# Post-norm decoder, token-id layer: quantisation steps one to a tile, scaled by ScalarE, normalisation behind tangent and square, and the last rows of the layer before it handled apart

### What is the reference?

```python
x = _layernorm(x + sublayer(x), axis=-1)   # (x - mean) / sqrt(var + eps)

# FP8 quantisation of ctx_2048 (the fifth sublayer's weight)
amax = jnp.max(jnp.abs(x))
scale = FP8_E4M3_MAX / jnp.maximum(amax, EPS)
q = jnp.clip(x * scale, -FP8_E4M3_MAX, FP8_E4M3_MAX).astype(jnp.float8_e4m3fn)
```

### Which lines change?

- Stage B, ScalarE: tangent and square of tile n come before the normalisation of tile n-2.
- Stage B, quantisation: five steps a block of the context tensor become three slots. ScalarE multiplies a block (128x2048) by the scale; VectorE takes exponent and step size in one slot, the minimum and the addition in the second, the subtraction in the third. Each iteration from 6 on has one slot; the search for the largest value moves from iterations 0 to 3 to iterations 1 to 4, and the scale from iteration 4 to 5.
- Stage A: the third batch's rows are no longer normalised by VectorE. VectorE takes their moments; GpSimd makes the inverse deviation and the shift, and ScalarE normalises them. The last batch's rows have a semaphore of their own.
- Stage A, ScalarE: the first two input gates of a batch come before the square roots instead of behind them.

```diff
--- before.py
+++ after.py
...
@@ -275,9 +276,9 @@
             sp.dma_start(xrow_last[:], d["x"][bass.ds((B - 1) * S, S), :].rearrange("(t p) n -> p t n", p=P)).then_inc(xr_last_in, 16)
             sp.dma_start(w_b, d["ctxT"].rearrange("e (k p) f -> p e k f", p=P)).then_inc(w_b_in, 16)
             store_rows(2)
-            for t in range(4 * B - 4, 4 * B):
-                sp.wait_ge(x1_ready, t + 1)
-                sp.dma_start(x1[t * P:(t + 1) * P, :], xrow_last[:, t - 4 * B + 4, :]).then_inc(out_done, 16)
+            for t in range(4):
+                sp.wait_ge(x1_last_ready, t + 1)
+                sp.dma_start(x1[bass.ds(((B - 1) * 4 + t) * P, P), :], xrow_last[:, t, :]).then_inc(out_done, 16)
             sp.wait_ge(zeroed, 16)
             sp.wait_ge(row_ready, 1)
             sp.wait_ge(ident_in, 16)
...
@@ -304,8 +305,13 @@
             for c in range(T):
                 pool.indirect_dma_start(table, bass.IndirectOffsetOnAxis(ap=slot[:, c:c + 1], axis=0),
                                         myself[:, c:c + 1], None).then_inc(scattered, 16)
-            for b in range(B):
-                inverse_deviations(b)
+            inverse_deviations(0)
+            inverse_deviations(1)
+            pool.wait_ge(vars_done, B - 1)
+            nc.gpsimd.tensor_tensor(rstd_before[:], mv_before[:, :, 1], power[:], ALU.pow).then_inc(rstd_done, 1)
+            pool.wait_ge(rstd_done, B - 1)
+            nc.gpsimd.tensor_tensor(shift[:], mv_before[:, :, 0], rstd_before[:], ALU.mult).then_inc(shift_done, 1)
+            inverse_deviations(B - 1)
 
         @block.scalar
         def _(act):
...
@@ -356,8 +362,8 @@
                     nc.scalar.activation(beta[:, m, :], a[:, m, :], ACT.Exp, scale=minus_twice_rate[:, m:m + 1])
                     nc.scalar.activation(a[:, m, :], a[:, m, :], ACT.Tanh, scale=rate[:, m:m + 1]).then_inc(a_ready, 1)
 
-            def input_gates(b):
-                for m in range(KH):
+            def input_gates(b, first, after):
+                for m in range(first, after):
                     act.wait_ge(tile_done, I_done(b, m))
                     nc.scalar.activation(z_of[b][:, m, :], ps[:, (I_at(b) + m) % 8, :], ACT.Tanh, scale=0.5,
                                          bias=half_b[:, m:m + 1]).then_inc(act_took, 1)
...
@@ -398,13 +405,18 @@
                     high_x(b + 1)
                 decays(b, 0, 3)
                 decays(b, 3, KH)
+                input_gates(b, 0, 2)
                 roots(b)
-                input_gates(b)
+                input_gates(b, 2, KH)
                 if b < B - 1:
                     right(b + 1)
             act.wait_ge(w_b_in, 16)
             for e in range(EXPERTS_B):
                 nc.scalar.copy(flat(w_b_hi[:, e]), flat(w_b[:, e])).then_inc(w_b_hi_ready, 1)
+            act.wait_ge(shift_done, 1)
+            for t in range(4):
+                nc.scalar.activation(xrow[:, t, :], xrow[:, t, :], ACT.Identity, bias=shift[:, t:t + 1],
+                                     scale=rstd_before[:, t:t + 1]).then_inc(x1_ready, 1)
 
         @block.tensor
         def _(pe):
...
@@ -675,6 +687,17 @@
                     dve.wait_ge(bo_in, 16)
                 steps.after(nc.vector.tensor_tensor(x_of[b][:], x_of[b][:], bo[:].unsqueeze(1).to_broadcast([P, KD, D]), ALU.add))
 
+            def rows_before_last():
+                for t in range(4):
+                    dve.wait_ge(tile_done, O_done(B - 2, t))
+                    nc.vector.tensor_tensor(xrow[:, t, :], ps[:, (O_at(B - 2) + t) % 8, :], xrow[:, t, :],
+                                            ALU.add).then_inc(dve_took, 1)
+                    dve.wait_ge(dve_took, (B - 2) * 4 + (t + 1))
+                    steps.after(nc.vector.bn_stats(stats[:, t, :], xrow[:, t, :]))
+                    steps.after(nc.vector.bn_aggr(mv_before[:, t, :], stats[:, t, :]))
+                nc.vector.tensor_scalar(mv_before[:, :, 0], mv_before[:, :, 0], -1.0, None, ALU.mult)
+                nc.vector.tensor_scalar(mv_before[:, :, 1], mv_before[:, :, 1], EPS, None, ALU.add).then_inc(vars_done, 1)
+
             def normed_rows(b):
                 rows = x_of[b]
                 for first, after, n in groups_of(b):
...
@@ -689,7 +712,7 @@
                     dve.wait_ge(rstd_done, n)
                     for t in range(first, after):
                         nc.vector.tensor_scalar(rows[:, t, :], rows[:, t, :], mv[:, t, 0:1], rstd[:, t:t + 1],
-                                                ALU.subtract, ALU.mult).then_inc(x1_ready, 1)
+                                                ALU.subtract, ALU.mult).then_inc(x1_ready if b < B - 1 else x1_last_ready, 1)
 
             rates()
             low_weights(wa_lo, wa, wa_hi, wa_hi_ready, wa_lo_ready)
...
@@ -726,7 +749,7 @@
             variances(3)
             recurrence(3)
             low_w_b()
-            normed_rows(2)
+            rows_before_last()
             normed_rows(3)
             steps.restart()
 EXPERTS_B = 4
...
@@ -773,11 +796,12 @@
         c_in, c_stored = [sem(f"c_in{b}") for b in range(B)], sem("stored_c")
         c_seen, c_amax_ready, c_amax_turned, c_amax_read, c_ready = (
             sem(n) for n in ("c_seen", "c_amax_ready", "c_amax_turned", "c_amax_read", "c_ready"))
-        OPS, FIRST_QUANT, LAST_QUANT = 5, B + 1, TILES_B
-
-        def parts_of_c(n):
-
-            return [divmod(i, OPS) for i in range(OPS * B) if FIRST_QUANT + i * (LAST_QUANT - FIRST_QUANT) // (OPS * B) == n]
+        c_scale_ready, c_scaled = sem("c_scale_ready"), sem("c_scaled")
+        FIRST_QUANT = B + 2
+
+        def part_of_c(n):
+
+            return divmod(n - FIRST_QUANT, 3)
         block = ctx.enter_context(nc.Block(no_gpsimd_drain=True))
 
         @block.sync
...
@@ -862,16 +886,23 @@
                 nc.scalar.activation(y[n % AHEAD][:], res[n % AHEAD][:], ACT.Identity, bias=shift[:, n:n + 1],
                                      scale=rstd[:, n:n + 1]).then_inc(y_ready, 1)
 
+            def scale_c(b):
+                act.wait_ge(c_scale_ready, 1)
+                nc.scalar.activation(c[:, b], c[:, b], ACT.Copy, scale=c_scale[:]).then_inc(c_scaled, 1)
+
             high_x(0)
             for n in range(TILES_B + 1):
                 if n + 1 < TILES_B:
                     high_x(n + 1)
                 if n >= 1:
                     high_h(n - 1)
+                if n < TILES_B:
+                    squares(n)
                 if n >= 2:
                     normalise(n - 2)
-                if n < TILES_B:
-                    squares(n)
+                b, part = part_of_c(n + 1)
+                if n + 1 >= FIRST_QUANT and b < B and part == 0:
+                    scale_c(b)
             normalise(TILES_B - 1)
 
         @block.tensor
...
@@ -917,12 +948,12 @@
 
             def turn_amax():
                 pe.wait_ge(c_amax_ready, 1)
-                pe.wait_ge(sum_ready, B - 2)
-                nc.tensor.transpose(ps[:, 6 + (B - 1) % 2, 0:P], c_amax_wide[:], ident[:]).then_inc(c_amax_turned, 1)
+                pe.wait_ge(sum_ready, B - 1)
+                nc.tensor.transpose(ps[:, 6 + B % 2, 0:P], c_amax_wide[:], ident[:]).then_inc(c_amax_turned, 1)
 
             def second_product(n, e):
                 pe.wait_ge(h_hi_ready, n + 1)
-                if n == B - 1:
+                if n == B:
                     pe.wait_ge(c_amax_read, 1)
                 if n >= 2:
 
...
@@ -937,7 +968,7 @@
                     turn_x(n + 1)
                 if n >= 1:
                     turn_h(n - 1)
-                if n == B:
+                if n == B + 1:
                     turn_amax()
                 if n < TILES_B:
                     first_product(n, e_now)
...
@@ -990,22 +1021,21 @@
 
             def scales_of_c():
                 dve.wait_ge(c_amax_turned, 1)
-                nc.vector.tensor_reduce(c_scale[:], ps[:, 6 + (B - 1) % 2, 0:P], AX_X, ALU.max).then_inc(c_amax_read, 1)
+                nc.vector.tensor_reduce(c_scale[:], ps[:, 6 + B % 2, 0:P], AX_X, ALU.max).then_inc(c_amax_read, 1)
                 dve.wait_ge(c_amax_read, 1)
                 steps.after(nc.vector.tensor_scalar(c_scale[:], c_scale[:], 1e-12, None, ALU.max))
                 steps.after(nc.vector.reciprocal(c_scale[:], c_scale[:]))
-                steps.after(nc.vector.tensor_scalar(c_scale[:], c_scale[:], FP8_MAX, None, ALU.mult))
+                nc.vector.tensor_scalar(c_scale[:], c_scale[:], FP8_MAX, None, ALU.mult).then_inc(c_scale_ready, 1)
 
             def quantise_c(b, part):
                 now = c[:, b]
                 if part == 0:
-                    steps.after(nc.vector.tensor_scalar(now, now, c_scale[:], FP8_MAX, ALU.mult, ALU.min))
+                    dve.wait_ge(c_scaled, b + 1)
+                    steps.after(nc.vector.tensor_scalar(big.bitcast(I32)[:], now.bitcast(I32), 0x7F800000, None, ALU.bitwise_and))
```

(25 more changed lines are left out.)

### What does the profiler show before the change?

One profiled execution on the slowest core, in us unless ns is written; L12 is line 12 of the kernel. 1 busy time (PEld: TensorE's weight loads), 2 busy tenths in 40 slices (PEclk: granted clock), 3 DMA queues, 4 the chain that ended last, 5 costly groups with the idle time before them and its releaser, 6 DMA issues. The chain is left out here.

```text
span 2452.0 us, 30730 instructions
## 1 busy us (share of the span) xinstructions
PE 2185.4 (89%) x10558; PEld 1122.0 (46%) x10559; DVE 1334.5 (54%) x3177; ACT 759.5 (31%) x1287; POOL 678.2 (28%) x1020
## 2 busy tenths in 40 slices
PE   9999979879999999889999987588888888799993
PEld 5787747655444444344444443233333333345441
DVE  6866767747222226376667674945757564522224
ACT  5554613320022211233434432523222322002223
POOL 1200013317323321323343433111213131125553
PEclk9999989979999999999999987689999999999996
DMA  7101232270067764453343410210000000064544
GB/s 268 64 35 52 86 124 73 78 286 10 24 226 244 247 202 147 114 113 91 78 88 74 100 43 16 98 69 2 1 18 1 19 27 19 18 207 85 89 85 152
DMA packets 101639, 231.30 MB, mean 94 GB/s; under 512 B 18854, under 2 KB 42582, under 8 KB 94334
## 3 DMA queue, kind: packets, MB, share of 16 engines
q1 hardware_dynamic: 78942, 187.64, 24.3%
q0 software_dynamic: 22560, 41.87, 7.8%
HBM read 170.49 MB, written 63.53 MB: 95 GB/s over the span
## 5 line engine op out<-in xcount | busy, mean ns | idle before, releaser
L2050 DVE CUSTOM_DVE_ANT_0 D_ps<-D_ps,D_mask 128x256 f32<-128x256 f32 (+1 forms) x512 | 186.5, 418 | 68.9 <-PE D_ps L1947 67.8
L1799 POOL TENSOR_SCALAR_AFFINE_SELECT D_probs<-D_probs 128x256 f32<-128x256 f32 x256 | 106.7, 423 | 287.5 <-ACT D_probs L1857 287.4
L1857 ACT ACTIVATE D_probs<-D_ps 128x512 f32<-128x512 f32 (+1 forms) x256 | 125.4, 543 | 164.8 <-PE D_ps L1969 164.7
L3050 DVE TENSOR_REDUCE F_neg_max<-F_ps 128x4 f32<-128x2048 f32 (+1 forms) x64 | 93.9, 1488 | 108.0 <-PE F_ps L2948 101.8
L3492 PE MATMUL G_ps<-G_gate_up,G_xgT 128*128 x304 | 136.9, 593 | 0.3 <-SPq L3311 0.3
L2800 ACT ACTIVATE F_probs<-F_ps 128x1536 f32<-128x1536 f32 (+1 forms) x48 | 76.4, 1592 | 186.0 <-PE F_ps L2964 186.0
L1360 PE MATMUL C_ps<-C_down_shared,C_hs 128*128 128x512 f32 x256 | 115.4, 600 | 2.0 <-DVE C_hs L1527 2.0
L1348 PE MATMUL C_ps<-C_xT,C_gate_shared 128*128 128x512 f32 x256 | 115.4, 593 | 0.5 <-ACT C_xT L1223 0.5
L1348 PE MATMUL C_ps<-C_xT,C_up_shared 128*128 128x512 f32 x256 | 115.1, 592 | 0.0
L1947 PE MATMUL D_ps<-D_k_stack,D_q_stack 96*128 96x256 bf16 (+1 forms) x512 | 92.6, 266 | 8.8 <-DVE D_maxima L2050 7.2
L1197 POOL DMA_INDIRECT expert_sums<-C_y,C_of_slot x32 | 50.5, 1577 | 173.3 <-ACT C_y L1264 104.7
(11 more groups left out here) (543 smaller groups left out, 4768.3 us busy)
## 6 DMA issues: line engine op xcount, KB each, us to landing
C_ring<-moe_experts_dram SPq DMA_DIRECT2D x32, 1536.0 KB, 7.2
qk_parts<-D_parts SPq DMA_DIRECT2D x32, 384.0 KB, 2.5
expert_sums<-A_zeros SPq DMA_DIRECT2D x1, 8192.0 KB, 28.0
C_ring<-expert_sums SPq DMA_DIRECT2D x5, 1536.0 KB, 9.9
D_q_stack<-qk_parts SPq DMA_DIRECT2D x16, 384.0 KB, 4.8
D_k_stack<-qk_parts SPq DMA_DIRECT2D x16, 384.0 KB, 7.8
B_w<-ctxT_dram SPq DMA_DIRECT2D x1, 4096.0 KB
B_c<-ctx_dram SPq DMA_DIRECT2D x4, 1024.0 KB, 8.2
```

The source lines that it names most:

```text
L1799: last = nc.gpsimd.affine_select(now[:, :, 0:P], now[:, :, 0:P], [[0, 2], [1, P]], ALU.is_ge, 0.0, base=0, channel_multiplier=-1)
L1857: nc.scalar.activation(probs[at % 2][:, 2 * pair:2 * pair + 2, 0:w], ps[:, 4 + unit % 3, :].rearrange("p (h q) -> p h q", h=2)[:, :, 0:w], ...
L2050: last = nc.vector.tensor_tensor_reduce(now, now, mask[:, first:256], 1.0, -3e38, ALU.add, ALU.max, maxima[n % 2][:, head, t:t + 1])
L3050: last = nc.vector.tensor_reduce(neg_max[n % 2][:, :, t], ps[:, 0:GROUP, at:at + w], AX_X, ALU.max, negate=True)
```

### How fast was the old version?

| what | value |
|---|---|
| time, median of 3 runs | 2456.22 us (2453.7 to 2457.41) |
| profiled execution | 2453.74 us, span 2452.0 us |
| granted TensorE clock, mean | 0.953 of full |
| TensorE busy | 2185.4 us (89%) |
| VectorE busy | 1334.5 us (54%) |
| ScalarE busy | 759.5 us (31%) |
| GpSimd busy | 678.2 us (28%) |
| stage B, from its first DMA issue to the next stage's first | 343.28 to 508.15 us |

### What was predicted before the run?

The prediction took TensorE, less its waits, to set the token-id stage's pace. It summed 11 us there, 3 at the border and 1 for the final tile to 15 us, from 2456.2 to 2441 us, range 2434 to 2449.

### Faster or slower?

The edit saved 1.0% of the run time.

The changed kernel takes 2430.27 us (median of 5 runs, 2428.71 to 2432.81), the kernel before 2456.22 us: a ratio of 0.9897, with a 95% interval of 0.9883 to 0.9911.

What follows compares the result with a forecast made beforehand.

Steps and rivals of the forecast that it cites:

- 14.1 us can be had in the token-id stage, 11 are won, and the rest stays since VectorE is nearly full.: Token-id stage: TensorE waits 8.5 us for the tangent-square product and 5.6 us for turned activations' low half; 11 us won.
- ScalarE's lateness of 2.3 us goes.: Token-id stage: an earlier tile's normalisation, waiting for GpSimd, delays the tangent; putting it behind tangent and square removes 2.3 us.
- The quantisation's share.: Token-id stage: VectorE's 2.28 us steps sit between product and moments, two in some tiles; one slot a tile relieves this.
- 3.0 us at the border, the gates nothing.: Border to token-id stage: VectorE loses a 1.12 us wait and 1.92 us of normalising, 3.0 us; first-stage gate reordering worth nothing.
- 1 us at the stage's end.: Token-id stage's final tile: it loses a quantisation step ahead of its moments, about 1 us.
- The rival, casts delayed by the scaling passes.: Token-id stage: ScalarE's scaling and steps delay TensorE's casts, half a microsecond a tile over 19 tiles, 2462 us; slower 0.02.

### Why was the prediction wrong?

The direction was right, and so was the cause that was named first, ScalarE held by a normalisation. The size was not: 15 us were forecast and 26 came, and VectorE's part was seen wrongly. The main cause of the outcome is ScalarE's order. With tangent and square put ahead of the normalisation, and nothing else changed, the kernel took 2433.99 us where the kernel before took 2455.27 us beside it, 21 us less (15 to 24 by the interval) of the 26. With everything changed but that order, the distances from tile to tile stayed 19.1 us longer.

- **"14.1 us can be had in the token-id stage, 11 are won, and the rest stays since VectorE is nearly full."** This step failed, twice over.
  - First, almost nothing stayed: of the 14.1 us 12.6 went, and the other 1.5 are the first tile's wait, which no order of the lists touches. The moments of a tile, which VectorE makes behind its quantisation step, were urgent only because ScalarE's normalisation waited for them with the next tangent behind it. Once the normalisation stands last, somewhat late moments hold nobody. VectorE was busy in 76% of the stretch before and in 85% after, and TensorE waited less. A slot of 3.83 us on VectorE costs 0.64 us a tile and one of 4.64 us costs 1.44, while the longest slot of the change, 2.5 us, costs nothing.
  - Second, 14.1 us was not what there was to win. In the 18 distances from tile to tile, 20.3 us were won. The listed waits there fell by 13.8 us (14.6 to 0.9), of which 1.1 are the wait for the column of the context tensor's largest values, which TensorE turns once to give the quantisation its scale (1.99 to 0.87). The prediction left that one out. Another 1.6 us were a stretch of half clock behind that wait. About 5 us stand in no list, since the wait of a stalled matmul group is counted from the modelled end of the one before. Such a group began at 485.04 us, 1.28 us behind its predecessor at 483.76, where 0.94 us is the unstalled distance: 0.34 us lost, 0.18 us listed.
- **"ScalarE's lateness of 2.3 us goes."** Right. The tangent starts 0.04 us behind the first product's end, and ScalarE's waits for the shift fell from 68.3 to 5.2 us.
- **The quantisation's share.** The prediction called it VectorE's half of the jam. The new schedule alone, in the kernel before, brought 1.4 us of the 20.3 and 1.75 us at the stage's end, 2448.33 us against 2455.27; the waits it took from the low half of h (5.6 to 1.2 us) came back at the tangent-square product (8.5 to 11.2 us). On top of the new order it adds 2.9 us (120.4 to 117.5 us). That needs ScalarE's scaling: with the same slots and the scaling back on VectorE the sum is 120.1 us.
- **"3.0 us at the border, the gates nothing."** This term's size was right by luck: TensorE's wait between the stages fell from 15.2 to 12.2 us. The account of it was not. VectorE came 2.3 us earlier from the reordered gates and 3.0 us from the moved rows, 5.3 us in all, and only about 3 could count, because TensorE's own last products end at 334.43 us, where VectorE in the kernel before came 3.17 us behind them. With the rows alone put back the wait was 12.6 us, with the gates alone 12.4 us, with both 15.2 us: each part nearly suffices, and neither is needed beside the other.
- **"1 us at the stage's end."** It was 1.8 us, from the last turn of h to the next stage's first load (13.24 to 11.43 us). The new order alone made this stretch 12.26 us and the new schedule alone 11.49, so the step that was named carries it, and it was priced too low. In the kernel before TensorE's last groups ran at part clock (0.68 from 495 to 500 us) and took 1.63, 1.91 and 1.44 us, where the changed kernel's took 1.19, 1.10 and 1.10. But with the column of largest values turned one tile later in the kernel before, they took 1.21, 1.10 and 1.20 us and the stretch was still 13.01 us, since the last group waits for VectorE anyway. So the clock is about 0.2 us of it.
- **The rival, casts delayed by the scaling passes.** It did not come about: ScalarE makes four passes of 2.0 us each, and the tiles around them take 6.49 us.

The traces account for 24.7 us: 2.6 at the border, 20.3 in the tiles and 1.8 at the end. The border brings 2.6 and not the 3.0 of the wait because TensorE's last products there end 0.4 us later (334.43 against 334.04 us). The medians' 26.0 hold 1.3 us more, within the spread of single executions (2451.41 to 2457.41 us before, 2428.71 to 2432.81 us after).

### What carries over to other kernels?

When an engine with a fixed list works for a faster one, look in its waits for an item that waits long and is needed late, with an item behind it that is needed at once; swapping the two can be worth more than rebalancing of load: here 17.4 us against 1.4, each by itself in the kernel before. Price a stall by the distance from start to start against that of an unstalled tile, not by the listed waits, and once the blocker is gone expect the whole distance to fall to the pacing engine's own. Where two parts of a change pull the same engine forward, find what ends the wait next: their gains do not add beyond it. Here 5.3 us on VectorE became 3.0.

### What did the runs show of the hardware?

TensorE's granted clock fell to half, 1.2 GHz, behind the 1.99 us wait in the kernel before (0.68 from 380 to 382 us, 0.50 from 382 to 384), and its next three groups of matmuls took 1.56 us more; two other kernels with that same 1.99 us wait, those with the new schedule and ScalarE's old order, had tiles of 10.55 and 10.36 us there too. Each time a shorter wait of the tangent-square product, 0.64 or 0.66 us, had come just before it. But in the kernel before a wait of 2.31 us near 415 us, and in a variant a wait of 2.48 us in the place of the first, left the clock at 1.00. At the stage's end three kernels have the same waits, 1.07, 1.32 and 0.68 us: in the kernel before the clock fell behind them (0.70 from 496 to 498 us, 0.50 from 498 to 500, the first group 1.63 us long), in the two with the new schedule and the old order it did not (first group 1.20 us). Neither the length of one wait nor the pattern of the last few decides it, in these traces, and what does stays open. The Trainium skill ("TensorE: Matmul & The Clock Gate", section "What's actually happening") says that there are two levels, 1.2 and 2.4 GHz; the stretches at 0.50 and 1.00 agree.
